# Gate product with its maximum in one VectorE operation, gate quantised on GpSimd, three buffers for u, in a fused transformer kernel

**Trace summary.** One profiled execution on the slowest core, in us unless ns is written; L12 is line 12 of the kernel. 1 busy time (PEld: TensorE's weight loads), 2 busy tenths in 40 slices (PEclk: granted clock), 3 DMA queues, 4 the chain that ended last, 5 costly groups with the idle time before them and its releaser, 6 DMA issues.

```text
span 2037.5 us, 40068 instructions
## 1 busy us (share of the span) xinstructions
PE 1777.5 (87%) x14812; PEld 1025.6 (50%) x14812; DVE 1505.5 (74%) x2123; ACT 1117.6 (55%) x1696; POOL 1010.6 (50%) x717
## 2 busy tenths in 40 slices
PE   6885999998998999899899989999998879882069
PEld 5773444554554455455445545544554457551058
DVE  5684577778778777877877787787678566698986
ACT  1222666656665665565565656556655624797810
POOL 0041666666666666666566666666666700131000
PEclk9897999999999999999999999999999989997579
DMA  8341000000100100010010001001000100234633
GB/s 294 115 166 39 8 20 15 14 15 23 37 14 15 46 14 14 15 46 15 14 43 17 15 14 43 18 14 40 19 16 14 45 15 0 84 150 148 214 105 124
DMA packets 68491, 105.78 MB, mean 52 GB/s; under 512 B 11248, under 2 KB 51824, under 8 KB 68336
## 3 DMA queue, kind: packets, MB, share of 16 engines
q1 hardware_dynamic: 56224, 85.43, 13.2%
q10 hardware_dynamic: 10704, 12.99, 1.8%
q0 software_dynamic: 1408, 5.24, 0.7%
HBM read 51.52 MB, written 31.46 MB: 41 GB/s over the span
## 4 chain that ended last, share of the span: by engine, by line
PE 60%; issue 15%; DVE 10%; ACT 9%; POOL 4%; SPq 0%; ACTq 0%; DMA 0%; DVEq 0%; POOLq 0%
PE ps L550 14%; PE ps L564 13%; PE ps L506 10%; PE ps L593 5%; ACT probs L777 4%; PE ps L584 4%; PE ps L709 4%; PE ps L527 4%; POOL psum_p L423 3%; PE ps L452 2%; DVE nmax L1075 2%; PE ps L575 2%; ACT gq L892 2%; ACT ubuf L874 1%; DVE inv L1089 1%
## 5 line engine op out<-in xcount | busy, mean ns | idle before, releaser
L777 ACT ACTIVATE probs<-ps,sc 128x640 f32<-128x640 f32 x640 | 508.7, 795 | 543.0 <-PE ps L550 542.7
L423 POOL TENSOR_TENSOR psum_p<-psum_p,probs 128x640 f32<-128x640 f32 x384 | 594.8, 1549 | 267.8 <-ACT probs L777 253.0
L1075 DVE TENSOR_REDUCE nmax<-ps 128x2 f32<-128x640 f32 x640 | 522.0, 816 | 193.7 <-PE ps L527 185.5
L564 PE MATMUL ps<-probs,v_part 128*64 128x320 f32 x2560 | 421.4, 451 | 0.0
L423 POOL TENSOR_TENSOR psum_p<-probs 128x640 f32<-128x640 f32 x128 | 197.2, 1541 | 227.7 <-ACT probs L777 227.7
L564 PEld LDWEIGHTS ps<-probs,v_part 128*64 128x64 f32 x2560 | 156.8, 137 | 164.6 <-issue 82.6
L527 PE MATMUL ps<-KH,QH 64*128 64x320 f16 x1280 | 195.8, 302 | 50.2 <-DVE nmax L1075 49.2
L550 PE MATMUL ps<-QH,KL 64*128 64x320 f16 x1280 | 193.0, 298 | 0.0
L550 PE MATMUL ps<-QH,dk_hi 64*128 64x320 f16 x1024 | 159.7, 308 | 18.2 <-ACT probs L777 13.8
L550 PEld LDWEIGHTS ps<-QH,dk_hi 64*128 64x128 f16 x1024 | 49.8, 93 | 221.7 <-ACT probs L777 111.5
L550 PE MATMUL ps<-QL,dk_hi 64*128 64x320 f16 x1024 | 154.7, 298 | 0.0
(11 more groups left out here) (197 smaller groups left out, 3453.9 us busy)
## 6 DMA issues: line engine op xcount, KB each, us to landing
inv_all<-inv SPq DMA_DIRECT2D x504, 40.0 KB, 1.9
xbuf<-x_t SPq DMA_DIRECT2D x32, 512.0 KB, 3.3
u_scratch<-ubuf SPq DMA_DIRECT2D x48, 320.0 KB, 2.2
uin<-u_scratch SPq DMA_DIRECT2D x30, 512.0 KB, 3.4
h_scratch<-h_all POOLq DMA_DIRECT2D x8, 640.0 KB, 3.9
h<-h_scratch SPq DMA_DIRECT2D x8, 640.0 KB, 4.4
h_scratch<-h SPq DMA_DIRECT2D x8, 640.0 KB, 3.5
hin<-h_scratch SPq DMA_DIRECT2D x10, 512.0 KB, 4.9
```

The costliest lines, as they stand in the source:

```text
L423: pool.tensor_tensor(dst, src, probs[:, N % RING, :, :], ALU.add).then_inc(sum_done, 1)
L564: last = mm(av[64 * h:64 * h + 64, :], v_part[S // 2 % 2][:, j, c:c + 64], probs[:, N % RING, h, :], start=j == 0, stop=j == TT - 1)
L777: fn(probs[:, N % RING, :, :], score, ACT.Exp, scale=S_SCORE).then_inc(prob_ready, 1)
L1075: v.tensor_reduce(nmax[:, half, 2 * t:2 * t + 2], peak, op=ALU.max, axis=AX.X, negate=True).then_inc(top_free, 1)
```

**Starting point.**

- time, median of 3 runs: 2039.08 us (2036.23 to 2040.27)
- profiled execution, its own time: 2039.17 us
- its span in the profile: 2037.5 us
- PE (TensorE) busy: 1777.5 us (87%)
- DVE (VectorE) busy: 1505.5 us (74%)
- ACT (ScalarE) busy: 1117.6 us (55%)
- POOL (GpSimd) busy: 1010.6 us (50%)

**Reference program.**

```python
def act_qdq(x):
    qmax = 2.0 ** (ACT_BITS - 1) - 1.0          # ACT_BITS = 16
    scale = jnp.maximum(jnp.max(jnp.abs(x)) / qmax, 1e-12)
    return jnp.clip(jnp.round(x / scale), -qmax - 1.0, qmax) * scale

def fixed_qdq_u16(x):
    scale = 1.0 / 65536.0
    return jnp.clip(jnp.round(x / scale), 0.0, 65535.0) * scale
...
x = act_qdq(x)
up = act_qdq(x @ lpbq_dequant(w_up).T)
gate = act_qdq(x @ lpbq_dequant(w_gate).T)
sig = fixed_qdq_u16(jax.nn.sigmoid(gate))
gate = act_qdq(gate * sig)
o = act_qdq(gate * up)
return o @ lpbq_dequant(w_down).T
```

**Modification.**

- Up stage: VectorE's product and its maximum become one `tensor_tensor_reduce`, which writes the negated product and keeps its maximum per row: the largest product on the negative side. The positive side comes from the largest positive gate: `gate_top` takes the plain maximum of each gate unit (36 in the gate stage, 4 during the wait for the maximum over partitions, 8 in the up stage), and one column goes through quantisation, sigmoid and product.
- GpSimd quantises the gate (`gq`) as well as the sigmoid; ScalarE keeps the copy and the sigmoid. `gq` and `sq` get three buffers, and the loops of this stage are unrolled.
- Gate stage: for batches 1 to 7 the quantisation of x and its high half move from VectorE to ScalarE; the low half stays on VectorE.
- Product with u: three buffers for `uin`, `uq` and `tq`; GpSimd quantises every third chunk of u.

```diff
-        pmax = place("pmax", [128, UNITS], F32)
+        pmax = place("pmax", [128, UNITS + 1], F32)
+        gpos = place("gpos", [128, UNITS], F32)
+        gtop = place("gtop", [128, 1], F32)
+        gq_top = place("gq_top", [128, 1], I16)
+        sg_top = place("sg_top", [128, 1], F32)
+        sq_top = place("sq_top", [128, 1], U16)
...
-        gq = [place(f"gq{i}", [128, T], I16, a) for i in range(2)]
+        gq = [place(f"gq{i}", [128, T], I16, a) for i in range(3)]
         sg = [place(f"sg{i}", [128, T], F32, a) for i in range(2)]
-        sq = [place(f"sq{i}", [128, T], U16, a) for i in range(2)]
+        sq = [place(f"sq{i}", [128, T], U16, a) for i in range(3)]
         a = [x_at]
-        uin = [place(f"uin{i}", [128, GC], F32, a) for i in range(2)]
-        uq = [place(f"uq{i}", [128, GC], I16, a) for i in range(2)]
-        tq = [place(f"tq{i}", [128, GC], I16, a) for i in range(2)]
+        uin = [place(f"uin{i}", [128, GC], F32, a) for i in range(3)]
+        uq = [place(f"uq{i}", [128, GC], I16, a) for i in range(3)]
+        tq = [place(f"tq{i}", [128, GC], I16, a) for i in range(3)]
...
-            for k in range(2):
+            for k in range(3):
                 sp.dma_start(uin[k][:, :], u_dram[:, k * GC:(k + 1) * GC]).then_inc(u_loaded[k], 16)
-            with sp.Fori(1, NG // 2) as c:
-                for k in range(2):
-                    sp.wait_ge(uq_ready, 2 * (c - 1) + k + 1)
-                    sp.dma_start(uin[k][:, :], u_dram[:, bass.ds(c * 2 * GC + k * GC, GC)]).then_inc(u_loaded[k], 16)
+            with sp.Fori(1, NG // 3) as c:
+                for k in range(3):
+                    sp.wait_ge(uq_ready[k], c)
+                    sp.dma_start(uin[k][:, :], u_dram[:, bass.ds(c * 3 * GC + k * GC, GC)]).then_inc(u_loaded[k], 16)
...
-            with pool.Fori(0, UNITS // 2) as c:
-                for k in range(2):
-                    n = 2 * c + k
-                    pool.wait_ge(sg_ready, n + 1)
-                    pool.wait_ge(p_ready, n + 1)
-                    pool.sem_inc(sq_start, 1)
-                    pool.tensor_scalar(sq[k][:, :], sg[k][:, :], 65536.0, 1.0, ALU.mult, ALU.mult).then_inc(sq_ready, 1)
+            unit_g = lambda n: G[:, n % FT, n // FT * T:n // FT * T + T]
+
+            def gate_quantised(n):
+                if n >= 3:
+                    pool.wait_ge(p_ready, n - 2)
+                pool.tensor_scalar(gq[n % 3][:, :], unit_g(n), S_GM, 1.0, ALU.mult, ALU.mult).then_inc(gq_ready, 1)
+
+            def sigmoid_quantised(n):
+                pool.wait_ge(sg_ready, n + 1)
+                if n >= 3:
+                    pool.wait_ge(p_ready, n - 2)
+                pool.tensor_scalar(sq[n % 3][:, :], sg[n % 2][:, :], 65536.0, 1.0, ALU.mult, ALU.mult).then_inc(sq_ready, 1)
+
+            pool.wait_ge(scales_ready, 2)
+            gate_quantised(0)
+            for n in range(UNITS):
+                if n + 1 < UNITS:
+                    gate_quantised(n + 1)
+                sigmoid_quantised(n)
+                if n == 20:
+                    pool.wait_ge(gtop_ready, 1)
+                    pool.tensor_scalar(gq_top[:, :], gtop[:, :], S_GM, 1.0, ALU.mult, ALU.mult).then_inc(gq_top_ready, 1)
+                if n == 24:
+                    pool.wait_ge(sg_top_ready, 1)
+                    pool.tensor_scalar(sq_top[:, :], sg_top[:, :], 65536.0, 1.0, ALU.mult, ALU.mult).then_inc(sq_top_ready, 1)
             all_max(2)
+            pool.wait_ge(scales_ready, 3)
+            for c in range(NG // 3):
+                pool.wait_ge(u_loaded[2], 16 * (c + 1))
+                pool.wait_ge(t_ready, 3 * c + 3)
+                pool.tensor_scalar(uq[2][:, :], uin[2][:, :], S_UM, 1.0, ALU.mult, ALU.mult).then_inc(uq_ready[2], 1)
             all_max(3)
...
-            with act.Fori(0, B) as b:
-                for f in range(FT):
-                    copy_unit(FT * b + f, f, G[:, f, bass.ds(b * T, T)])
+            for n in range(UNITS):
+                b, f = divmod(n, FT)
+                if f == 1 and b + 1 < B:
+                    act.wait_ge(xl_ready, b + 1)
+                    fn(xq[:, :], X32[:, (b + 1) * (XB // 2):(b + 1) * (XB // 2) + KT * T], ACT.Copy, scale=S_XI).then_inc(xq_chain, 1)
+                if f == 2 and b + 1 < B:
+                    act.wait_ge(xq_chain, b + 2)
+                    fn(X[:, (b + 1) * XB:(b + 1) * XB + KT * T], xq[:, :], ACT.Copy).then_inc(xh_ready, 1)
+                copy_unit(n, f, G[:, f, b * T:(b + 1) * T])
             fn(warm[:, :], ones[:, 0:1], ACT.Sigmoid)
-            with act.Fori(0, B) as b:
-                for f in range(FT):
-                    n = FT * b + f
-                    act.wait_ge(u_stored[f % 3], 16 * (2 * b + f // 3))
-                    act.wait_ge(u_max, n + 1)
-                    copy_unit(UNITS + n, f, ubuf[f % 3][:, :])
-
-                    if f == 0:
-                        act.wait_ge(scales_ready, 2)
-                    act.wait_ge(p_ready, n + 1)
-                    fn(gq[f % 2][:, :], G[:, f, bass.ds(b * T, T)], ACT.Copy, scale=S_GM).then_inc(gq_ready, 1)
-                    act.wait_ge(gq_ready, n + 1)
-                    fn(sg[f % 2][:, :], gq[f % 2][:, :], ACT.Sigmoid, scale=S_G).then_inc(sg_ready, 1)
+            for n in range(UNITS):
+                f = n % FT
+                if n >= 3:
+                    act.wait_ge(u_stored[f % 3], 16 * (n // 3))
+                    act.wait_ge(u_max, n - 2)
+                copy_unit(UNITS + n, f, ubuf[f % 3][:, :])
+                act.wait_ge(gq_ready, n + 1)
+                if n >= 2:
+                    act.wait_ge(sq_ready, n - 1)
+                fn(sg[n % 2][:, :], gq[n % 3][:, :], ACT.Sigmoid, scale=S_G).then_inc(sg_ready, 1)
+                if n == 22:
+                    act.wait_ge(gq_top_ready, 1)
+                    fn(sg_top[:, :], gq_top[:, :], ACT.Sigmoid, scale=S_G).then_inc(sg_top_ready, 1)
 
             act.wait_ge(scales_ready, 3)
-            with act.Fori(0, NG // 2) as c:
-                for k in range(2):
-                    n = 2 * c + k
-                    act.wait_ge(t_ready, n + 1)
-                    fn(tq[k][:, :], Gf[:, bass.ds(n * GC, GC)], ACT.Copy, scale=S_TM).then_inc(tq_ready, 1)
-                    act.wait_ge(u_loaded[k], 16 * (c + 1))
-                    fn(uq[k][:, :], uin[k][:, :], ACT.Copy, scale=S_UM).then_inc(uq_ready, 1)
+            with act.Fori(0, NG // 3) as c:
+                for k in range(3):
+                    act.wait_ge(t_ready, 3 * c + k + 1)
+                    fn(tq[k][:, :], Gf[:, bass.ds(c * 3 * GC + k * GC, GC)], ACT.Copy, scale=S_TM).then_inc(tq_ready, 1)
+                    if k < 2:
+                        act.wait_ge(u_loaded[k], 16 * (c + 1))
+                        fn(uq[k][:, :], uin[k][:, :], ACT.Copy, scale=S_UM).then_inc(uq_ready[k], 1)
...
-            def tensor_max(k, parts):
+            def tensor_max(k, parts, between=lambda: None):
 
                 for n, p in enumerate(parts):
                     ins = v.tensor_reduce(sc[:, 30 + n:31 + n], p, op=ALU.max, axis=AX.X)
                     if n < len(parts) - 1:
                         scale_link(ins, wait=False)
                 ins.then_inc(red_ready, 1)
+                between()
                 dve.wait_ge(red_done, k + 1)
                 return [sc[:, 18 + 2 * k + n:19 + 2 * k + n] for n in range(len(parts))]
 
-            def quant_scale(top, unit, scale, mult):
+            def quant_scale(top, unit, scale, mult, sign=1.0):
 
 
                 scale_link(v.tensor_scalar(S_TMP, top, unit, 1.0 / QMAX16, ALU.mult, ALU.mult))
                 scale_link(v.tensor_scalar(scale, S_TMP, 1e-12, None, ALU.max))
                 scale_link(v.reciprocal(S_ALL, scale))
-                ins = v.tensor_scalar(mult, S_ALL, unit, None, ALU.mult)
-                return ins
+                return v.tensor_scalar(mult, S_ALL, unit, sign, ALU.mult, ALU.mult)
...
-            def quantise_x(b):
-
-                dve.wait_ge(xl_ready, b)
-                v.tensor_scalar(xq[:, :], X32[:, bass.ds(b * (XB // 2), KT * T)], S_XI, None, ALU.mult).then_inc(xq_chain, 1)
-                dve.wait_ge(xq_chain, b + 1)
-                part = lambda hl: X[:, bass.ds(b * XB + hl * KT * T, KT * T)]
-                v.tensor_copy(part(0), xq[:, :]).then_inc(xh_ready, 1)
+            part = lambda b, hl: X[:, b * XB + hl * KT * T:b * XB + (hl + 1) * KT * T]
+
+            def low_of_x(b):
                 dve.wait_ge(xh_ready, b + 1)
-                v.tensor_tensor(part(1), xq[:, :], part(0), ALU.subtract).then_inc(xl_ready, 1)
-
-            def gate_maxima(b, fs):
-                for f in fs:
-                    n = FT * b + f
-                    dve.wait_ge(unit_copied, 3 + n + 1)
-                    v.tensor_reduce(gmax[:, bass.ds(n, 1)], G[:, f, bass.ds(b * T, T)], op=ALU.max, axis=AX.X,
-                                    apply_absolute_value=True).then_inc(g_max, 1)
```

(96 more changed lines are left out.)

**Effect.** Change in run time: -0.31%.

The changed kernel takes 2032.24 us (2028.46 to 2036.57), against 2037.2 us of the kernel before in the same comparison: ratio 0.9969, 95% interval 0.9957 to 0.998. It is faster, clear of the noise, but by about 5 us (0.3%) where some 20 were forecast, and it lies just outside the range given. The profiled execution has a span of 2030.3 us.

A forecast was written before the change was run, and what follows sets the result against it. With VectorE and ScalarE relieved, TensorE at 1.65 us a unit was to bound the up stage. Sum: 2039 - 19 - 7 + 4 + 0 to 2, about 2018 us; predicted 2017, 8 in 10 between 2006 and 2032.

The forecast's parts named there:

- left-over maxima: Up stage: eight positive maxima of gate units remaining for VectorE, taken as 6 us; some 7 us added to TensorE's 48 x 1.65.
- 19 us were forecast: Up stage: net saving, from 48 units at 2.19 us (105 us) to 86 us; its start gets no better.
- The forecast's way to the other side: Up stage: fused operation at half the plain product's rate, stage saves nothing, about 2044 us; no own chance, slower overall 0.07.
- Forecast -7 us: Product with u: three buffers and GpSimd's third remove most of VectorE's 8.1 us of waiting, saving 7 us.
- 4 us come back: Last maximum over partitions: late after GpSimd's elementwise work, as one before came 3.84 us late; about 4 us lost.
- Forecast 0 to 2 us lost: Gate stage: TensorE is full (79.39 of 80 us), so a late x part costs up to 2 us.

**Why the prediction was wrong.**

**The main cause.** In the up stage each of 48 units has two quantisations on GpSimd (of the gate, `gq`, and of its sigmoid, `sq`) and a product of the two on VectorE. The stage had been held by VectorE, with three operations a unit, and by ScalarE. Both were relieved, and yet it only went from 105.5 to 100.8 us, because the new limit is one that no engine's own work shows: VectorE's product reads two operands from SBUF, GpSimd's quantisations read from SBUF, and these do not run side by side. Alone they take 0.79 (gq), 0.82 (product) and 0.72 us (sq); taking turns, a unit needs 2.03 to 2.13 us, where it had needed 2.19. With nothing changed but the second operand of the product, which came from PSUM (old values, so not the gate product), the same operations took 0.81, 0.81 and 0.73 us, the stage 79.6 us and the kernel 2009 us instead of 2032: the turns cost 21 us of the stage. Buffers were not the cause: with a fourth one for gq and sq, and more lead, the stage stayed at 100.8 us.

The Trainium skill states this rule ("SBUF — State Buffer", section "Who interferes with whom"): a VectorE instruction with two SBUF inputs contends with a GpSimd instruction that reads SBUF, the ports that they share are an exclusive lock, and the order of issue decides which of the two waits. The traces agree that one waits: 1.36 us for the product that started 0.10 us after gq, 1.28 us for the sq issued while the product was under way, and 0.72 to 0.80 us for GpSimd beside a one-input maximum. On the order they agree where the starts lie 0.1 us or more apart. In the late units gq's record starts 0.05 us ahead of the product's, and yet gq is the one that waits (1.46 us); at that distance the records don't show which read first, and it goes either way.

**The step that failed.** The forecast added the work of each engine separately: VectorE 1.46 us a unit and an accumulator, GpSimd two operations at 0.73 us, TensorE 1.65 us, so TensorE would limit, and with 7 us for left-over maxima the stage would take 86 us. The single prices were right: the fused product alone takes 0.82 us, reading the accumulator 0.08 us, and with the PSUM operand the stage took 79.6 us, even less than 86. What failed is that GpSimd's time was taken as free beside VectorE's. It seemed so in the kernel before, where sq took 0.732 us while VectorE was always busy; but there, from the third unit on, sq fell almost wholly on VectorE's two one-input maxima (one sq from 1760.26 to 1760.99 us, maxima from 1760.01 to 1761.5). Only at the start of the stage had sq and the product met, and there the trace of before had a sign of it: the product took 1.15 us, where the later ones took 0.81.

```profile
1755.81 1.42 POOL L438 TENSOR_SCALAR sq<-sg 128x640 uint16<-128x640 f32 x2 [10.75 <-issue]
1756.75 1.15 DVE L1272 TENSOR_TENSOR G<-gq,sq 128x640 int16 x1 [10.62 <-POOL sq L438]
...
1759.28 0.81 DVE L1272 TENSOR_TENSOR G<-gq,sq 128x640 int16 x1
```

For up stage and its start together 19 us were forecast and 7.1 measured; these 12 us are most of the miss. Of the 7.1, 2.4 came from the start, of which the forecast had said that it gets no better (and put 2.4 us of extra maxima there, which its sum left out): GpSimd's first operation came 6.8 us after the maximum over partitions where it had been 10.8. Why that gap became shorter, no run tells.

**The part moved for nothing.** The forecast called the move of the gate quantisation to GpSimd needed, since ScalarE was nearly full. That was so: with the quantisation back on ScalarE, ScalarE is busy 98.81 of 103.49 us. But the move only exchanged this limit for the shared reads: the kernel takes 2032.5 us with it undone and 2032.2 with it, each some 0.3% under the kernel before. Taking GpSimd's gate quantisation down to one column, with no engine doing it instead, gave 2016 us.

**The rival that was named.** The forecast's way to the other side was a fused operation at half rate. It would have cost about 2.2 us a unit, near the 2.03 to 2.13 measured, and 2044 us in all, where 2032 were measured; but its reason is wrong: by itself the operation is no slower than the plain product (0.82 us against 0.817).

**The product with u.** Forecast -7 us, measured -4.1. In the steady state VectorE is full: three chunks take 6.78 us, or 2.26 a chunk, where from the first product on it had been 2.49 on average. But of the 8.1 us of waiting that the forecast wanted to remove, 2.7 us was the wait for the first chunk, which stayed (2.6 us), and the first three chunks took 9.10 us: GpSimd's first quantisation of u started 7.10 us after the maximum over partitions and ran 2.03 us, and VectorE waited 1.20 us for it. That one started while a product was under way; GpSimd's other nine, which ran beside maxima or began well ahead of a product, took 1.12 us each. It is the same meeting of reads as in the up stage.

**The maximum over partitions.** Forecast: 4 us come back at the last maximum, since GpSimd now has elementwise work ahead of it. That maximum came at once (VectorE waited 0.55 us); GpSimd had been idle for 8.87 us by then, longer than the delays that follow, so the delay was probably hidden. The loss was at the one before, +2.7 us: it starts 8.59 us after GpSimd's last elementwise operation, where this delay was 7.26 us in the kernel before, and VectorE's work after that operation, which hides a part of it, went from 3.4 to 2.1 us. The delay was 5.9 to 8.2 us in the four variants, so that half of the loss is within what varies between profiles. That 2.7 us lies near the forecast's 4 is luck: it is another maximum.

**The gate stage.** Forecast 0 to 2 us lost, measured 3.1. With a second maximum per unit VectorE is busy 9.4 to 9.5 us of 10, the low half of x comes late, and TensorE, which had waited 4.9 us for it in all (the first time), now waits six times:

```profile
PE ps L724 <- DVE X L1273: 6.4, 6, 4.9
```

The rest of the 3.1 us was not taken apart; the granted clock of the first 10 us was 0.78 instead of 0.83 of full speed. In the last stage, +1.4 us, the first matmuls ran at the lower of the two clock levels (granted 0.50; 0.42 us each, then 0.27) for 5.8 us instead of 3.0; why, no run tells.

**What to carry to other kernels.**

When work is moved to GpSimd to run beside VectorE, count the VectorE operations with two SBUF operands and the GpSimd operations that read SBUF as one queue, not as two engines; if their sum is over the limit of the other engines, the sum is the limit. The sum comes out a little high: here the three durations add up to 2.33 us, and the pace was 2.03 to 2.13. Durations of one kind of operation that jump between two values, here 0.8 and 1.3 to 1.5 us, are the sign of it, and the view to look at is the timeline of a few units. Give such a product an operand in PSUM, or let GpSimd's work fall beside one-input maxima, before adding buffers, which did nothing for this stage. The PSUM operand was only tried with old values, so that a kernel can have the right ones there at no cost is not shown.

**What the hardware showed that was not expected.**

- The turn-taking goes by whole operations and either side can lose: the product 0.82 or 1.36 us, gq 0.79 or 1.46, sq 0.72 or 1.28. It was enough that one of the product's two operands came from PSUM to end it (0.81, 0.81 and 0.73 us on average).
- The product with maximum and accumulator costs no more than a plain product, 0.82 us for 640 columns, and 0.08 us for reading the accumulator.
- From a maximum over partitions to GpSimd's first elementwise operation 6.8 and 7.1 us passed in the changed kernel, with no work of GpSimd in the trace; for the first 3.4 and 2.1 us of it the scale was not ready yet, and the rest has no cause in the trace. The other way, from the last elementwise operation to the maximum after the up stage, it was 5.9 to 8.6 us in the six profiles, and for 2.0 to 3.5 us of that VectorE was still at work.
